# Six more places for gathered rows in a mixture-of-experts decoder layer, an earlier transpose of block 0, and low halves of weights in four pieces

## The chip, the cores and the metric

The kernel runs on one core of one Trainium2 chip. The metric is the device time of one execution in microseconds (us). Three runs of the kernel before gave 477.07, 478.20 and 480.09 us; their median is 478.2 us.

## What is computed

A decoder layer in float32 on 16 sequences of 64 tokens, width 256 (1024 tokens in all): self attention, cross attention, then a feed-forward part with one shared network and 16 experts of which each token uses four. Only the last part matters here:

```python
x = x + attn(layernorm(x), ...)
x = x + xattn(layernorm(x), ctx_2048, ...)
# feed-forward part, xf = layernorm(x) as (1024, 256), E = 16, INTER = 176, TOPK = 4
scores = sigmoid(xf @ gate_w.T)            # biased, two of four groups kept, four experts chosen
w = chosen scores / their sum              # cw: (1024, 16), zero where not chosen
h = silu(einsum('td,edh->teh', xf, w1)) * einsum('td,edh->teh', xf, w3)
y = einsum('teh,ehd,te->td', h, w2, cw)
z = silu(xf @ sw1) * (xf @ sw3) @ sw2      # shared network
x = x + y + z
```

## The kernel before

The feed-forward part starts at about 264 us of the profiled span. It has three stages.

**Shared stage** (to about 325 us). Eight tiles of 128 tokens go through the shared network: `z_first(i)` (two products on TensorE), silu and product on ScalarE and VectorE, `z_transposed(i)`, `z_second(i)` (the product with sw2 into the bank `ps_z`), and `z_added(i)` on VectorE, which adds it to the residual `X`. In the gaps VectorE works out the routing: which token rows each block of 128 rows takes (`row_source`, semaphore s_src), where its results go (`row_target`, s_dst), and which expert a block belongs to (`block_owner`, turned into a column of the weight store, `block_weights`, s_owner, L1414 to L1421).

**Block stage** (about 325 to 454 us). The chosen rows form NB = 47 blocks of 128 rows, sorted by expert, with the owner looked up at run time (`value_load`). A block `b` goes through this chain:

- POOL (GpSimd) issues `rows_in(b)`, L905 to L909, an indirect DMA that gathers 128 rows of 1 KB from `token_rows` in DRAM into one of `ring` = 9 places: three of `rows_in`, two of `f_xn`, two of `xq`, two halves of `wx`. This is called the gather of b here.
- TensorE transposes the rows (`rows_T`, L1745 to L1758) into `ps_x[b % 2]`, which is `ps_outT` or `ps_y`; `ps_outT` is also the bank `ps_z` of the shared stage. ScalarE copies the high half (`x_high`, L1078), VectorE subtracts for the low half (`x_low`, L1445).
- `up(b)`, `gated_T(b)`, `down(b)` on TensorE with `silu`, `h_high` on ScalarE and `gated`, `h_low` on VectorE between them. Each product is three matmuls (high by high, high by low, low by high, `split3`, L124 to L126). The program writes them for all engines as one pipeline: step i holds up(i), gated_T(i-1), down(i-2), rows_T(i+2).
- ScalarE copies the result into one of three `rows_out` buffers (`rows_ready`, L1090 to L1094); for b >= 3 it first waits until the DMA that emptied that buffer has landed. As ScalarE works in order, the copies, silus and casts behind it wait too.
- POOL issues `rows_out(b)`, L911 to L916, an indirect DMA that writes 128 rows to `expert_rows` in DRAM. This is called the scatter of b here.

POOL's order is 9 gathers, then for each b: scatter b, gather b + 9 (the last nine scatters have no gather behind them). VectorE also makes the low halves of the experts' weights (`weight_low(e)`, one subtraction of 128 x 1216 with both inputs in SBUF, L237): experts 1 to 3 before the block stage, expert 4 + i at the end of step i, so twelve of them in steps 0 to 11. ScalarE makes the high halves (L230), expert 8 + i at the end of step i.

**Final stage** (about 454 to 474.6 us). SP (the DMA queue that SyncE issues) reads `expert_rows` back, VectorE adds them to `X` with the routing weights, SP writes the output.

The store of weights is one SBUF region, slot(e) = (15 - e) * SLOT with SLOT = 2432 columns, high half first, low half second; the raw weights land where the low half will be. Experts 12 to 15 take columns 0 to 9728, which the shared stage uses until its end, so SP loads them after `f_down` has counted eight tiles (L842 to L844).

Of the kernel before, what the change touches and what calls it, by code (L numbers as in the profile page):

```python
# [60 lines left out]

def slot(e):
    return (E - 1 - e) * SLOT
# [462 lines left out]
def attention_phase(nc, com, X, QR, KR, V, ident, staged, s_qk, s_vb, mask, ident_b, d, tab, rows, out_d):  # L526
# [10 lines left out]
    with ExitStack() as ctx:  # L537
# [44 lines left out]
        ring = len(row_slots)  # L582
        xT = [late(f"rows_T_{n}", [P, 2, D], F32R) for n in ("hi", "lo")]
# [141 lines left out]
        b_in = [k.sem(f"b_rows_in{i}") for i in range(ring)]  # L725
# [17 lines left out]
        def transposed(g):  # L743
# [6 lines left out]
            return [(banks[kc], [x[:, kc, tok] for x in com.xnT]) for kc in range(KC)]  # L750

# [31 lines left out]
        def _(sp):  # L783
# [58 lines left out]
            for e in range(12, E):  # L842
                expert(e)
            for r in range(TOPK):  # L844
# [11 lines left out]
        def _(pool):  # L856
# [48 lines left out]
            def rows_in(b):  # L905
                if b >= ring:
                    pool.wait_ge(b_xT, b - ring + 1)
                nc.gpsimd.indirect_dma_start(  # L908
                    out=row_slots[b % ring], out_offset=None, in_=tab,  # L909
                    in_offset=bass.IndirectOffsetOnAxis(ap=src_i[:, 1, b:b + 1], axis=0)).then_inc(b_in[b % ring], 16)  # L910
# [10 lines left out]
            for b in range(ring):  # L921
                rows_in(b)
            pool.wait_ge(s_dst, 1)
            for b in range(NB):
                rows_out(b)
                if b + ring < NB:
                    rows_in(b + ring)

        @block.scalar
        def _(act):  # L930
# [141 lines left out]
            z_high(NT - 1)  # L1072

            def x_high(b):
# [3 lines left out]
                nc.scalar.copy(xT[0][:, b % 2, :], ps_x[b % 2][:, 0:D]).then_inc(b_xhi, 1)  # L1078
# [16 lines left out]

            x_high(0)
# [14 lines left out]
        def _(dve):  # L1111
# [153 lines left out]
            def weight_low(e):  # L1265
                expert_low(nc.vector, dve, com, e, com.s_wlo)
# [153 lines left out]
            nc.vector.tensor_scalar(owner_i[:], owner[:], float(-SLOT), float(E * SLOT), ALU.mult, ALU.add  # L1420
# [6 lines left out]
            z_added(NT - 1)  # L1427
# [13 lines left out]
            def x_low(b):  # L1441
# [3 lines left out]
                nc.vector.tensor_tensor(xT[1][:, b % 2, :], ps_x[b % 2][:, 0:D], as_f32(xT[0][:, b % 2, :]),  # L1445
                                        ALU.subtract).then_inc(b_xlo, 1)

            weight_low(3)
            x_low(0)
            x_low(1)  # L1450
            for i in range(NB + 1):
# [6 lines left out]
                if DVE_FIRST + i < E:  # L1458
                    weight_low(DVE_FIRST + i)
# [15 lines left out]
        def _(pe):  # L1475
# [269 lines left out]
            z_second(NT - 1)  # L1745

            def rows_T(b):
                pe.wait_ge(b_in[b % ring], 16 * (b // ring + 1))
                if b >= 2:
                    pe.wait_ge(b_xlo, b - 1)  # L1750
                elif b == 0:
                    pe.wait_ge(z_add, NT)
                else:
                    pe.wait_ge(s_dst, 1)
                for kc in range(KC):
                    last = nc.tensor.transpose(ps_x[b % 2][:, kc * P:(kc + 1) * P],
# [156 lines left out]
```

## Time and profile before

| what | value |
|---|---|
| time of three runs, median | 478.2 us (477.07 to 480.09) |
| time of the profiled execution | 476.38 us |
| its span, first to last instruction | 474.6 us |
| busy share of the span | PE 83%, PEld 74%, VectorE 73%, POOL 45%, ScalarE 41% |
| first gather issued | 312.6 us |
| first up product of a block | 326.9 us |
| first scatter issued | 333.5 us |
| last gather issued | 439.3 us |
| last scatter issued | 453.7 us |

PE is TensorE's matmuls, PEld its weight loads, which overlap them. The span is the time of the profiled execution less 1.8 us that lie outside the first and last instruction. Busy shares are averages over stages that are limited by different things, so the block stage has to be read by itself. In a timeline row stand the start, the duration, the engine, the line, the operation, output <- inputs, shapes, the number of instructions merged, and in brackets the idle time of the engine before it with what ended it. "issue" there means that nothing that the profile shows was waited for.

### The profile page before, as it was taken

How to read it: one execution, taken by the hardware profiler on the slowest of the kernel's cores; microseconds unless marked ns; L12 is line 12 of the kernel's file. 1: busy time of each engine (PE TensorE's matmuls, PEld its weight loads, DVE VectorE, ACT ScalarE, POOL GpSimd, SP SyncE). 2: the span in 40 equal slices, each digit the busy share in tenths (PEclk: the TensorE clock that was granted, in tenths of full speed). 3: DMA queues.
4: the chain of work that ended last, by engine and by line, in shares of the span. 5: the costliest groups of instructions: out<-in, count | busy, mean ns of one | idle time of the engine just before them, and what ended most of it. 6: DMA issues, size and time to landing. Idle time of an engine off the chain costs nothing.

```text
span 474.6 us, 8385 instructions
## 1 busy us (share of the span) xinstructions
PE 395.9 (83%) x2515; PEld 348.9 (74%) x2515; DVE 345.3 (73%) x735; ACT 193.0 (41%) x466; POOL 214.3 (45%) x204
## 2 busy tenths in 40 slices
PE   1999996779999999999996777897988889988810
PEld 0788884679998898988884567796877788887700
DVE  6999999367778898888967899977965543443437
ACT  2211121334455563655644353244943444544400
POOL 4299995032423231332311200053787777777520
PEclk9999998989999999999999787899989999999965
DMA  4342203464355252510107170029322233323267
GB/s 144 133 135 68 84 31 77 104 156 112 81 115 113 49 115 52 118 36 0 41 5 301 44 256 0 1 65 400 114 69 87 91 102 100 77 67 83 56 211 231
DMA packets 39715, 48.92 MB, mean 103 GB/s; under 512 B 22172, under 2 KB 30751, under 8 KB 39424
## 3 DMA queue, kind: packets, MB, share of 16 engines
q1 hardware_dynamic: 35168, 38.10, 27.7%
q0 software_dynamic: 4512, 10.37, 7.5%
q8 instruction: 19, 0.31, 0.3%
q14 instruction: 16, 0.13, 0.1%
HBM read 29.57 MB, written 8.26 MB: 80 GB/s over the span
## 4 chain that ended last, share of the span: by engine, by line
PE 44%; DVE 19%; issue 6%; POOL 5%; DMA 4%; ACT 2%; DVEq 0%; SPq 0%; ACTq 0%; POOLq 0%
PE ps_outT L1508 4%; PE ps_scores L1486 4%; PE ps_scores L124 3%; PE ps_y L124 2%; PE ps_scores L125 2%; PE ps_scores L126 2%; DMA expert_rows<-rows_out,row_target 2%; PE ps_y L125 2%; PE ps_y L126 2%; PE ps_x_scores L124 2%; PE ps_probsT L1496 2%; DMA ranked_rows<-expert_rows 2%; DVE probabilities L1151 2%; DVE row_max L1147 2%; PE ps_x_out L1539 2%
## 5 line engine op out<-in xcount | busy, mean ns | idle before, releaser
L860 POOL TENSOR_TENSOR probabilities<-probabilities,row_inv 128x512 f32<-128x512 f32 x32 | 33.4, 1044 | 113.1 <-DVE row_inv L1159 113.1
L914 POOL DMA_INDIRECT expert_rows<-rows_out,row_target x47 | 50.4, 1072 | 25.1 <-issue 12.8
L933 ACT ACTIVATE probabilities<-probabilities 128x512 f32<-128x512 f32 x32 | 20.2, 631 | 64.8 <-DVE probabilities L1151 64.8
L124 PE MATMUL ps_y<-wo_hi,out_T_hi 128*128 128x256 f32 x128 | 40.2, 314 | 0.0
L908 POOL DMA_INDIRECT rows_in<-token_rows,row_source x17 | 19.1, 1124 | 44.3 <-DVE row_source L1409 39.4
L125 PE MATMUL ps_y<-wo_lo,out_T_hi 128*128 128x256 f32 x128 | 36.1, 282 | 0.0
L126 PE MATMUL ps_y<-wo_hi,out_T_lo 128*128 128x256 f32 x128 | 36.0, 281 | 0.0
L1486 PEld LDWEIGHTS ps_scores<-k_blocks,q_tile 128*128 128x128 f32 x256 | 34.8, 197 | 1.7
L1147 DVE TENSOR_REDUCE row_max<-ps_scores 128x8 f32<-128x512 f32 x32 | 21.9, 685 | 18.2 <-PE ps_scores L1486 18.0
L1508 PE MATMUL ps_outT<-probs_T,v_blocks 128*128 128x256 f32 x128 | 33.8, 386 | 1.3 <-DVE out_T_lo L1128 1.3
L1486 PE MATMUL ps_scores<-k_blocks,q_tile 128*128 128x128 f32 x256 | 34.6, 279 | 0.0
L1128 DVE TENSOR_TENSOR out_T_lo<-ps_outT,out_T_hi 128x512 fp32r<-128x512 f32 x32 | 22.0, 689 | 15.5 <-ACT out_T_hi L946 15.4
L124 PE MATMUL ps_transposed<-xnT_hi,w_hi 128*128 128x512 f32 x80 | 31.5, 394 | 0.0
L125 PE MATMUL ps_transposed<-xnT_lo,w_hi 128*128 128x512 f32 x80 | 31.4, 392 | 0.0
L126 PE MATMUL ps_transposed<-xnT_hi,w_lo 128*128 128x512 f32 x80 | 31.3, 391 | 0.0
L1445 DVE TENSOR_TENSOR rows_T_lo<-ps_outT,rows_T_hi 128x256 fp32r<-128x256 f32 x24 | 10.2, 424 | 27.0 <-ACT rows_T_hi L1078 26.9
L1445 DVE TENSOR_TENSOR rows_T_lo<-ps_y,rows_T_hi 128x256 fp32r<-128x256 f32 x23 | 9.7, 423 | 26.2 <-ACT rows_T_hi L1078 26.2
L402 ACT CAST w_hi<-w_raw 128x512 fp32r<-128x512 f32 x12 | 7.5, 622 | 46.8 <-PE ps_transposed L126 41.1
L124 PEld LDWEIGHTS ps_y<-wo_hi,out_T_hi 128*128 128x128 f32 x128 | 24.3, 190 | 2.7 <-issue 2.3
L1508 PEld LDWEIGHTS ps_outT<-probs_T,v_blocks 128*128 128x128 f32 x128 | 21.9, 191 | 4.3 <-issue 2.2
L125 PEld LDWEIGHTS ps_y<-wo_lo,out_T_hi 128*128 128x128 f32 x128 | 24.4, 190 | 0.4
L126 PEld LDWEIGHTS ps_y<-wo_hi,out_T_lo 128*128 128x128 f32 x128 | 24.3, 190 | 0.0
(305 smaller groups left out, 1301.9 us busy)
## 6 DMA issues: line engine op xcount, KB each, us to landing
expert_raw<-in_experts SPq DMA_DIRECT2D x16, 608.0 KB, 7.1
q_tile<-q_rotated SPq DMA_DIRECT2D x64, 128.0 KB, 2.4
ranked_rows<-expert_rows SPq DMA_DIRECT2D x4, 1024.0 KB, 7.0
w_raw<-in_wqk SPq DMA_DIRECT2D x10, 256.0 KB, 2.8
v<-in_wo SPq DMA_DIRECT2D x2, 1024.0 KB, 5.3
k_blocks<-k_rotated SPq DMA_DIRECT2D x64, 32.0 KB, 1.9
v_blocks<-v SPq DMA_DIRECT2D x32, 64.0 KB, 2.2
x<-in_x SPq DMA_DIRECT2D x4, 256.0 KB, 3.6
```

Source lines behind the costliest of these rows:

```text
L124: pe.matmul(out, w[0][w_sl], x[0][x_sl], start=first, stop=False)
L125: pe.matmul(out, w[0][w_sl], x[1][x_sl], start=False, stop=False)
L126: return pe.matmul(out, w[1][w_sl], x[0][x_sl], start=False, stop=last)
L860: nc.gpsimd.tensor_tensor(e, e, bc(ri[:, q % 4, :], 2, SEQ), ALU.mult).then_inc(s_norm, 1)
L908: nc.gpsimd.indirect_dma_start(out=row_slots[b % ring], out_offset=None, in_=tab, in_offset=bass.IndirectOffsetOnAxis(ap=src_i[:, 1, b:b + ...
L914: nc.gpsimd.indirect_dma_start(out=rows, out_offset=bass.IndirectOffsetOnAxis(ap=dst_i[:, b:b + 1], axis=0), in_=yb[:, b % 3, :], in_offse ...
L933: nc.scalar.activation(EX[:, q % 4, :, :], EX[:, q % 4, :, :], ACT.Exp, scale=SCALE).then_inc(s_exp, 1)
L1128: nc.vector.tensor_tensor(lo, ps_o[:].rearrange("p (c s) -> p c s", s=SEQ), as_f32(hi), ALU.subtract).then_inc(s_olo, 1)
L1147: nc.vector.tensor_reduce(mx[:, r % 2, :], part, AX.X, ALU.max).then_inc(s_max, 1)
L1445: nc.vector.tensor_tensor(xT[1][:, b % 2, :], ps_x[b % 2][:, 0:D], as_f32(xT[0][:, b % 2, :]), ALU.subtract).then_inc(b_xlo, 1)
L1486: last = nc.tensor.matmul(ps_s[r % 2][:, x * P:(x + 1) * P], Q[ring][:, gh, m0:m0 + P], KB[ring][:, gh, s, b, :], start=False, stop=x == 3)
L1508: last = nc.tensor.matmul(ps_o[:, x * 2 * P:(x + 1) * 2 * P], VB[ring][:, b, 2 * x + gh, :], PT[:, q % 2, x, :], start=True, stop=True)
```

## The change

- **Places.** A new tile `first_rows` holds six more row places at columns 8192 to 9728 of the weight region. Blocks 0 to 5 use it once; blocks 6 and on use the old ring of nine. POOL issues 15 gathers before the first scatter, and behind scatter b stands gather b + 15, so 32 gathers stand among the scatters where 38 did.
- **Slots.** Experts 12 to 15 change their order in the region, so that expert 15 lies at columns 7296 to 9728, over `first_rows`. SP waits for the transposes of six blocks before it loads expert 15. The address of a block's weights takes three more small operations on VectorE.
- **Block 0.** Its transposes stand in front of the last shared product `z_second(7)`, in the bank `ps_y`, and block 1 takes `ps_outT` after the last `z_added`. VectorE's `x_low(0)` moves ahead of `z_added(7)` and `weight_low(3)`. TensorE's wait for the owners moves behind both transposes.
- **Low halves.** `weight_low` of experts 4 to 15 is written as four subtractions of 304 columns.

```diff
+TURN = E - EARLY
...
 def slot(e):
-    return (E - 1 - e) * SLOT
+    return (E - 1 - e if e < TURN else e - TURN) * SLOT
...
+        first_rows = nc.alloc_sbuf_tensor_at("first_rows", [P, 6, D], F32, offset=com.base + 4 * 8192)
+        ahead = first_rows.shape[1]
+        def rows_at(b):
+            return first_rows[:, b, :] if b < ahead else row_slots[(b - ahead) % ring]
...
-            for e in range(12, E):
+            for e in range(12, E - 1):
                 expert(e)
+            sp.wait_ge(b_xT, ahead)
+            expert(E - 1)
...
             def rows_in(b):
-                if b >= ring:
+                if b >= ahead + ring:
                     pool.wait_ge(b_xT, b - ring + 1)
...
-            for b in range(ring):
+            for b in range(ahead + ring):
                 rows_in(b)
             pool.wait_ge(s_dst, 1)
             for b in range(NB):
                 rows_out(b)
-                if b + ring < NB:
-                    rows_in(b + ring)
+                if b + ahead + ring < NB:
+                    rows_in(b + ahead + ring)
...
+            def weight_low(e, parts=1):
+                dve.wait_ge(com.s_whi, e + 1)
+                n = W_E // parts
+                for j in range(parts):
+                    hi = slice(slot(e) + j * n, slot(e) + (j + 1) * n)
+                    lo = slice(slot(e) + W_E + j * n, slot(e) + W_E + (j + 1) * n)
+                    last = nc.vector.tensor_tensor(com.W[:, lo], com.raw[e][:, j * n:(j + 1) * n],
+                                                   as_f32(com.W[:, hi]), ALU.subtract)
+                last.then_inc(com.s_wlo, 1)
...
-            nc.vector.tensor_scalar(owner_i[:], owner[:], float(-SLOT), float(E * SLOT), ALU.mult, ALU.add
+            turned = tmp[0:1, 0:NB]
+            then(nc.vector.tensor_scalar(turned, owner[:], 2.0, float(-1 - E - TURN), ALU.mult, ALU.add))
+            then(nc.vector.scalar_tensor_tensor(turned, owner[:], TURN + 0.5, turned, ALU.is_ge, ALU.mult))
+            then(nc.vector.tensor_tensor(turned, turned, owner[:], ALU.subtract))
+            nc.vector.tensor_scalar(owner_i[:], turned, float(SLOT), float(E * SLOT), ALU.mult, ALU.add
...
+            x_low(0)
+            z_added(NT - 1)
             weight_low(3)
-            x_low(0)
...
-                    weight_low(DVE_FIRST + i)
+                    weight_low(DVE_FIRST + i, 4)
...
             z_transposed(NT - 1)
-            z_second(NT - 1)
...
-            pe.wait_ge(s_owner, 1)
             rows_T(0)
+            z_second(NT - 1)
             rows_T(1)
+            pe.wait_ge(s_owner, 1)
```

(The lines of the kernel after are numbered higher by 3 at its head and by up to 26 at its end: L914 becomes L929, L908 becomes L923, L237 becomes L1286 for the low halves, L1756 becomes L1781, L124 becomes L127.)

On POOL, from the first gather to the second scatter, there stood before:

```order
L908 DMA rows_in<-token_rows,row_source 128x256 [waits e_sources,f_token_rows]
L908 DMA rows_in<-token_rows,row_source 128x256 x2
L908 DMA f_xn<-token_rows,row_source 128x256 x2
L908 DMA xq<-token_rows,row_source 128x256 x2
L908 DMA wx<-token_rows,row_source 128x256 x2
L914 DMA expert_rows<-rows_out,row_target 4096x256 [waits b_rows_ready,e_targets]
L908 DMA rows_in<-token_rows,row_source 128x256 [waits b_rows_transposed]
L914 DMA expert_rows<-rows_out,row_target 4096x256 [waits b_rows_ready]
```

and now:

```order
L923 DMA first_rows<-token_rows,row_source 128x256 [waits e_sources,f_token_rows]
L923 DMA first_rows<-token_rows,row_source 128x256 x5
L923 DMA rows_in<-token_rows,row_source 128x256 x3
L923 DMA f_xn<-token_rows,row_source 128x256 x2
L923 DMA xq<-token_rows,row_source 128x256 x2
L923 DMA wx<-token_rows,row_source 128x256 x2
L929 DMA expert_rows<-rows_out,row_target 4096x256 [waits b_rows_ready,e_targets]
L923 DMA rows_in<-token_rows,row_source 128x256 [waits b_rows_transposed]
```

Six gathers moved from among the scatters to the front of the first one. On VectorE, at the end of the shared stage and in step 0, there stood before (`x<-ps_outT` is z_added, `experts<-expert_raw_53` the low half of expert 3, `_54` that of expert 4, `rows_T_lo` is x_low):

```order
L1328 TENSOR_TENSOR x<-ps_outT,x 128x256 [waits f_down]
L237 TENSOR_TENSOR experts<-expert_raw_53,experts 128x1216 [waits f_expert_hi]
L1445 TENSOR_TENSOR rows_T_lo<-ps_outT,rows_T_hi 128x256 [waits b_rows_T_hi]
L1445 TENSOR_TENSOR rows_T_lo<-ps_y,rows_T_hi 128x256 [waits b_rows_T_hi]
L1432 TENSOR_TENSOR gated<-ps_scores,silu 128x176 [waits f_gated_transposed,f_silu]
L1445 TENSOR_TENSOR rows_T_lo<-ps_outT,rows_T_hi 128x256 [waits b_up,b_rows_T_hi]
L237 TENSOR_TENSOR experts<-expert_raw_54,experts 128x1216 [waits f_expert_hi]
```

and now:

```order
L1470 TENSOR_TENSOR rows_T_lo<-ps_y,rows_T_hi 128x256 [waits b_rows_T_hi]
L1350 TENSOR_TENSOR x<-ps_outT,x 128x256 [waits f_down]
L1286 TENSOR_TENSOR experts<-expert_raw_53,experts 128x1216 [waits f_expert_hi]
L1470 TENSOR_TENSOR rows_T_lo<-ps_outT,rows_T_hi 128x256 [waits b_rows_T_hi]
L1457 TENSOR_TENSOR gated<-ps_scores,silu 128x176 [waits f_gated_transposed,f_silu]
L1470 TENSOR_TENSOR rows_T_lo<-ps_y,rows_T_hi 128x256 [waits b_up,b_rows_T_hi]
L1286 TENSOR_TENSOR experts<-expert_raw_54,experts 128x304 [waits f_expert_hi]
L1286 TENSOR_TENSOR experts<-expert_raw_54,experts 128x304 x3
```

The low half of block 0's rows moved in front of two instructions, and the low half of expert 4 became four instructions, as did the eleven after it.

## Rows read from the trace of the kernel before

**Rows 1.** waits, 315 to 474 us: engine, line, what it waited for, total, times, longest
```profile
ACT rows_out L1094 <- DMA expert_rows<-rows_out,row_target: 54.2, 35, 3.0
DVE rows_T_lo L1445 <- ACT rows_T_hi L1078: 53.1, 36, 3.2
...
POOL expert_rows L914 <- ACT rows_out L1094: 12.3, 5, 8.3
```

**Rows 2.** timeline of POOL: start us, duration us, line, operation, idle before it
```profile
312.63 1.20 POOL L908 DMA_INDIRECT rows_in<-token_rows,row_source  x1 [39.43 <-DVE row_source L1409]
...
324.21 0.95 POOL L908 DMA_INDIRECT wx<-token_rows,row_source  x1 [0.30 <-issue]
333.45 1.02 POOL L914 DMA_INDIRECT expert_rows<-rows_out,row_target  x1 [8.30 <-ACT rows_out L1094]
...
336.20 1.98 POOL L914 DMA_INDIRECT expert_rows<-rows_out,row_target  x1 [0.30 <-issue]
338.49 1.91 POOL L908 DMA_INDIRECT rows_in<-token_rows,row_source  x1 [0.30 <-issue]
```

**Rows 3.** busy POOL in two stretches of the block stage (us, busy, count of instructions)
```profile
333.45:362.31 28.86, 23.98 (x16) 0.94 0.24 75
362.31:440.57 78.26, 59.96 (x60) 1.00 0.31 87
```

**Rows 4.** timeline of DVE: low halves in one piece beside those POOL rows
```profile
333.62 1.42 DVE L237 TENSOR_TENSOR experts<-expert_raw,experts 128x1216 fp32r<-128x1216 f32 x1
...
335.87 1.42 DVE L237 TENSOR_TENSOR experts<-expert_raw,experts 128x1216 fp32r<-128x1216 f32 x1
337.20 0.34 DVE L1432 TENSOR_TENSOR gated<-ps_scores,silu 128x176 f32<-128x176 f32 x1
337.45 0.42 DVE L1438 TENSOR_TENSOR gated_T_lo<-ps_x_queries,gated_T_hi 128x256 fp32r<-128x256 f32 x1
...
338.13 1.42 DVE L237 TENSOR_TENSOR experts<-expert_raw,experts 128x1216 fp32r<-128x1216 f32 x1
```

**Rows 5.** timeline of PE, full clock: first matmul of three up products in a row
```profile
390.92 0.42 PE L124 MATMUL ps_scores<-experts,rows_T_hi 128*128 x1 [1.30 <-issue]
...
393.04 0.41 PE L124 MATMUL ps_x_scores<-experts,rows_T_hi 128*128 x1
...
395.65 0.42 PE L124 MATMUL ps_scores<-experts,rows_T_hi 128*128 x1 [0.25 <-issue]
```

**Rows 6.** timeline of PE at the end of the stage: first matmuls of up products
```profile
439.53 0.42 PE L124 MATMUL ps_x_scores<-experts,rows_T_hi 128*128 x1 [0.27 <-issue]
...
442.03 0.42 PE L124 MATMUL ps_scores<-experts,rows_T_hi 128*128 x1
...
445.44 0.42 PE L124 MATMUL ps_x_scores<-experts,rows_T_hi 128*128 x1 [1.03 <-DVE rows_T_lo L1445]
...
447.77 0.42 PE L124 MATMUL ps_scores<-experts,rows_T_hi 128*128 x1 [0.18 <-issue]
```

**Rows 7.** timeline of PE at the hand-over: block 0 transposed, then multiplied
```profile
325.32 0.41 PE L1756 MATMUL ps_outT<-ident,rows_in 128*128 128x128 f32 x2 [0.61 <-DVE x L1328]
...
326.94 0.40 PE L124 MATMUL ps_scores<-experts,rows_T_hi 128*128 128x352 f32 x1 [0.99 <-DVE rows_T_lo L1445]
```

**Rows 8.** timeline of DVE: small routing operations and what follows them
```profile
311.31 0.21 DVE L1408 TENSOR_SCALAR row_source<-ps_y 128x48 int32<-128x48 f32 x1 [2.64 <-PE ps_y L1729]
311.56 0.19 DVE L1409 TENSOR_SCALAR row_source<-row_source 128x48 int32<-128x48 int32 x1
...
316.15 0.40 DVE L1328 TENSOR_TENSOR x<-ps_outT,x 128x256 f32<-128x256 f32 x1
```

**Rows 9.** timeline of PE: block 5 transposed
```profile
336.91 0.38 PE L1756 MATMUL ps_outT<-ident,xq 128*128 128x128 f32 x2
```

**Rows 10.** instructions on the tile expert_raw: ns least/median/most, first and last start
```profile
L230 ACT CAST experts<-expert_raw x16: 1208/1217/1241, 276.6 to 344.7; 128x1216 fp32r<-128x1216 f32 x16
...
DMA to landing us min/median/max: 3.8/7.1/9.4
```

More of the change, by code:

```diff
@@ L724, in attention_phase @@
         z_add = k.sem("z_added")
-        b_in = [k.sem(f"b_rows_in{i}") for i in range(ring)]
+        b_in = [k.sem(f"b_rows_in{i}") for i in range(ahead + ring)]
         b_xT = k.sem("b_rows_transposed")
@@ L750, in transposed, with landing @@
             return [(banks[kc], [x[:, kc, tok] for x in com.xnT]) for kc in range(KC)]
+        def landing(b):
+            if b < ahead:
+                return b_in[b], 1
+            return b_in[ahead + (b - ahead) % ring], (b - ahead) // ring + 1
         def tokens(g):
@@ L905, in rows_in @@
             def rows_in(b):
-                if b >= ring:
+                if b >= ahead + ring:
                     pool.wait_ge(b_xT, b - ring + 1)
                 nc.gpsimd.indirect_dma_start(
-                    out=row_slots[b % ring], out_offset=None, in_=tab,
-                    in_offset=bass.IndirectOffsetOnAxis(ap=src_i[:, 1, b:b + 1], axis=0)).then_inc(b_in[b % ring], 16)
+                    out=rows_at(b), out_offset=None, in_=tab,
+                    in_offset=bass.IndirectOffsetOnAxis(ap=src_i[:, 1, b:b + 1], axis=0)).then_inc(landing(b)[0], 16)
             def rows_out(b):
@@ L1071, in _ @@
                     expert_high(nc, act, com, i)
-            z_high(NT - 1)
             def x_high(b):
@@ L1077, in x_high @@
                     act.wait_ge(b_up, b - 1)
-                nc.scalar.copy(xT[0][:, b % 2, :], ps_x[b % 2][:, 0:D]).then_inc(b_xhi, 1)
+                nc.scalar.copy(xT[0][:, b % 2, :], ps_x[(b + 1) % 2][:, 0:D]).then_inc(b_xhi, 1)
             def silu(b):
@@ L1094, in rows_ready @@
                 nc.scalar.copy(yb[:, b % 3, :], ps_b[b % 2][:, 0:D]).then_inc(b_y, 1)
+            z_high(NT - 1)
             x_high(0)
@@ L1426, in _ @@
             z_tile(7)
-            z_added(NT - 1)
             def gated(b):
@@ L1744, in _ @@
             z_transposed(NT - 1)
-            z_second(NT - 1)
             def rows_T(b):
-                pe.wait_ge(b_in[b % ring], 16 * (b // ring + 1))
+                sem, n = landing(b)
+                pe.wait_ge(sem, 16 * n)
                 if b >= 2:
@@ L1751, in rows_T @@
                 elif b == 0:
+                    pe.wait_ge(s_dst, 1)
+                else:
                     pe.wait_ge(z_add, NT)
-                else:
-                    pe.wait_ge(s_dst, 1)
                 for kc in range(KC):
-                    last = nc.tensor.transpose(ps_x[b % 2][:, kc * P:(kc + 1) * P],
-                                               row_slots[b % ring][:, kc * P:(kc + 1) * P], ident[:])
+                    last = nc.tensor.transpose(ps_x[(b + 1) % 2][:, kc * P:(kc + 1) * P],
+                                               rows_at(b)[:, kc * P:(kc + 1) * P], ident[:])
                 last.then_inc(b_xT, 1)
```

6 lines of the change are left out of this document (2 added, 4 removed).

## The prediction

> **What bounds the kernel now.** The busy shares give TensorE 83% of the span, and in the block stage it is busy most of the time; so I first read what it could do alone. Where nothing holds it, one up product starts 2.12 us after the last (390.92 to 393.04), and the next, which is held, 2.61 us after that [rows 5]. The stage has 47 blocks, so it could take 100 us. The waits say what holds it: ScalarE's copy into `rows_out` waited 54.2 us in 35 places for a scatter to land, and VectorE's `rows_T_lo` waited 53.1 us behind ScalarE [rows 1]. This is one chain: a scatter is late, ScalarE stands in front of its copy, and the next high half, silu and cast stand behind it.
>
> Why are scatters late? POOL's timeline shows one indirect DMA after another with 0.30 us between them once the first scatter has started, and an idle time of 8.30 us in front of that first scatter, when nine gathers were issued and no result was ready [rows 2]. The stretches give its pace. From scatter 8 (362.31) to scatter 38 (440.57) 60 instructions, so 30 pairs of scatter and gather, take 78.26 us: 2.61 us a pair, 1.00 us busy each [rows 3]. That is more than TensorE's 2.12, so POOL is the bound. From scatter 0 to scatter 8 (16 instructions) it is slower: 28.86 us, 23.98 busy, which is 23.98 - 16 x 1.00 = 8.0 us more than the same instructions cost later [rows 3].
>
> Those 8.0 us lie beside VectorE's low halves. The low half that starts at 335.87 ends at 337.29; the scatter that starts at 336.20 ends at 338.18, 0.89 later. The low half of 338.13 ends at 339.55, the gather of 338.49 at 340.40, 0.85 later. The scatter of 333.45, which started 0.17 before a low half (333.62), took 1.02 [rows 2, 4]. So a POOL DMA that starts under a low half waits for its end and then needs 0.85; one that has started is not held, and the low half isn't either (1.42 in all three).
>
> Behind the last gather (scatter 38, 440.57) POOL has slack and TensorE is the bound: up products at 439.53, 442.03, 445.44, 447.77 [rows 6]. The final stage isn't touched.
>
> **Part 1, six more places.** The same 94 DMAs are issued; six gathers move from behind the first scatter into the 8.30 us before it. Gather 8 ends at 324.21 + 0.95 = 325.16 [rows 2]. Six more at 0.97 + 0.30 are 7.6 us; one meets the undivided low half of expert 3 (up to 0.9), two or three meet a piece (0.4 together, part 2). Scatter 0 then starts at 325.16 + 0.30 + 7.6 + 1.3 = 334.4, 0.9 later than 333.45. From there 32 pairs stand where 38 did. Before: 333.45 + 38 x 2.61 + 8.0 = 440.6, which is the trace's 440.57. After: 334.4 + 32 x 2.61 = 417.9, plus the holds of part 2.
>
> The six blocks that no longer cost POOL a pair still cost TensorE 2.12 each, 12.7 us. What follows then is as before from scatter 38 on: I let TensorE catch up in the same way (8.24 us for three blocks, [rows 6]) and end the same. So of the six gathers moved only 6 x (2.61 - 2.12) = 2.9 us is gained, less the 0.9 of the late scatter 0: -2.0.
>
> **Part 2, four pieces.** From [rows 4]: 176 columns take 0.25 from start to start (337.20 to 337.45), 1216 take 1.33 (335.87 to 337.20), so 1.04 ns a column and 0.07 fixed. A low half in four is 1216 x 1.04 + 4 x 0.07 = 1.53, 0.20 more. VectorE's step goes from 2.26 (335.87 to 338.13, [rows 4]) to 2.46, still under POOL's 2.61, so the 12 x 0.20 are hidden by POOL's pace; without that cover they would cost 2.4. What the pieces do to POOL, the trace doesn't show. Lower bound of a hold: nothing, if POOL always comes between. Upper bound: the whole 1.53, if it never does. I take "the port is free at each piece's end": a DMA that starts under a piece waits half of 0.38, 0.2. Ten low halves (steps 2 to 11) beside twenty DMAs, of which 1.53/2.8 = 55% start under one, give 11 x 0.2 = 2.2 us in place of 8.0: -5.8. I take this value because the held DMAs ended 0.85 to 0.89 after the low half, which is no more than a free DMA (0.97) less its first tenth: POOL lost no time in getting in.
>
> The Trainium skill has a rule here (SBUF — State Buffer, section "Who interferes with whom"): a VectorE instruction with two SBUF inputs contends with a GpSimd instruction that reads SBUF, and for the lock on the shared pair of ports issue order decides who blocks, for the whole instruction. By that, the holds agree with the rows above, but a piece issued behind a started DMA would wait for it as well; that is rival 2.
>
> **Part 3, block 0 and the addresses.** Now block 0 is transposed at 325.32 and multiplied at 326.94, 0.99 of it a wait for `rows_T_lo` [rows 7]. Moved forward, this wait goes: up(0) could start about 1.2 earlier. Against it stand three more chained operations on VectorE, 0.25 each (311.31 to 311.56), in front of a z_added at 316.15 for which the shared stage waits: +0.75 at most [rows 8]. Net up to 0.5 earlier or 0.3 later. Neither reaches the end: scatter 0 waits for POOL (334.4), and its result is ready before 333.45 already. Cost and gain 0; if POOL weren't the cover, -0.5 to +0.3. The wait of SP for six transposes holds only expert 15's load and the read-back far behind it. Block 5 is transposed at 336.91 [rows 9]; a load lands 7.1 us after issue, at most 9.4 [rows 10]: 344 to 346.4. ScalarE's last cast now starts at 344.7 [rows 10], a step of 2.6 later in the new kernel if POOL holds the steps as I think. So 0, at worst 1.7 us.
>
> **The sum.** Scatter 32: 417.9 + 2.2 = 420.1. Plus 12.7 = 432.8, against 440.57: -7.8 us. The profiled execution's span becomes 474.6 - 7.8 = 466.8, its time 476.38 - 7.8 = 468.6. The three runs' median is 1.8 above that execution, which gives 470.4; I say 470.
>
> **Rivals.**
> 1. *Pieces keep POOL out.* VectorE starts a piece before the last has ended (337.20 against 337.29, [rows 4]), so the port may pass from piece to piece. A hold is then as before plus 0.1 to 0.2, about 1.0. Three or four fall on the added gathers (scatter 0 at 336.6 to 337), eight on the pairs: 337 + 83.5 + 8.2 + 12.7 = 441.4, +0.8: 477 to 479. Against it: POOL got in at once at an end. For it: no row shows POOL between two such instructions.
> 2. *VectorE is held (ends slower).* If each piece can be stopped by a running DMA, each step has two DMAs of 0.97 in it: VectorE's step is 2.46 + 1.94 = 4.4, and twelve are 53 us; VectorE's step 0 begins some half a step behind the up product of 326.94 [rows 7], at about 328, so they end at 381. From block 10 on 22 pairs (57.4) and 12.7 follow: 451.5 against 440.57, about +11: 489. It decides above 3.5 us a step, that is 1.0 us of hold; below that it only eats the gain. Against it: the low half beside the scatter of 333.45 took 1.42 like the others [rows 2, 4].
> 3. *The six places alone.* If both rivals' effects are half there, -2 to -4: 474 to 476. And if no hold is left and scatter 0 isn't late, -10.9: 467.
>
> **Chances.** Forecast (with -5 to -11 around it) 0.68; rival 1 with rival 3's half case 0.25; rival 2 0.07. The forecast's own range is 467 to 473; execution to execution adds 1.5. Eight times in ten needs part of rival 1: 465.5 to 478. About 1% is what a measurement of this kernel can tell from no change. Faster by over 1% is the forecast and a little of the half case, 0.71; within 1% 0.22; slower 0.07.
>
> **What would show it.** Fifteen gathers in front of scatter 0, and it at 334 to 335 (near 337: rival 1). POOL's DMAs beside low halves at 1.0 to 1.4, none near 2. The pieces near 0.4 us each; 1 us and more is rival 2. Scatter 32 near 420, and from there up products every 2.1 to 2.2. ScalarE's wait for scatters falls from 54 to about 25. If TensorE's pace behind scatter 32 is 2.6 and not 2.1, something other than POOL held it, and 3 us of the gain are gone.

## The result, and the profile after

| | before | after |
|---|---|---|
| median of 16 runs | 477.1 us (474.65 to 480.19) | 474.34 us (471.18 to 476.74) |
| ratio to before, 95% interval | 1 | 0.9927 (0.9900 to 0.9955) |
| span of the profiled execution | 474.6 us | 473.7 us |
| first gather issued | 312.6 | 313.4 |
| scatter 0 / scatter 1 issued | 333.5 / 336.2 | 334.7 / 340.2 |
| scatter 8 / scatter 32 | 362.3 / 425.0 | 361.5 / 426.7 |
| last scatter issued | 453.7 | 452.6 |
| ScalarE's copies waiting for a scatter to land | 54.2 us, 35 times | 33.3 us, 23 times |

0.9927 is 3.5 us of 477.1 (2.1 to 4.8), under half of the 7.8 us that were forecast and, by the whole interval, within 1% of no change. The 16 runs of before also put it at 477.1 and not at the 478.2 from which the forecast of 470 was taken. The fourteen profiled executions differ in more than the kernel. The first gather falls anywhere between 312.6 and 316.0 us in the fourteen traces of this study; nothing ahead of it was changed, so from here on times are counted from it. The granted clock of TensorE, averaged over the execution, was 0.942 in the profiled execution of after, the lowest of its sixteen (475.52 us), and 0.955 in the one of the same kernel run again (e12 below, 472.13 us). So wherever a trace is held against after, the one of e12 is given beside it.

The waits of after, from 315 to 474 us (columns as in [rows 1]):

```profile
DVE rows_T_lo L1470 <- ACT rows_T_hi L1092: 39.6, 35, 3.9
ACT rows_out L1108 <- DMA expert_rows<-rows_out,row_target: 33.3, 23, 3.5
...
POOL expert_rows L929 <- ACT rows_out L1108: 10.9, 10, 1.4
...
POOL rows_in L923 <- ACT rows_out L1108: 3.2, 1, 3.2
```

ScalarE's wait for scatters fell from 54.2 to 33.3 us (forecast: about 25). But the last row is new: POOL itself waited, at a gather. Its timeline, against [rows 2]:

```profile
332.92 1.28 POOL L923 DMA_INDIRECT wx<-token_rows,row_source  x1 [0.30 <-issue]
334.69 1.02 POOL L929 DMA_INDIRECT expert_rows<-rows_out,row_target  x1 [0.49 <-issue]
338.93 0.98 POOL L923 DMA_INDIRECT rows_in<-token_rows,row_source  x1 [3.22 <-ACT rows_out L1108]
340.22 2.18 POOL L929 DMA_INDIRECT expert_rows<-rows_out,row_target  x1 [0.30 <-issue]
342.70 2.11 POOL L923 DMA_INDIRECT rows_in<-token_rows,row_source  x1 [0.30 <-issue]
345.11 1.01 POOL L929 DMA_INDIRECT expert_rows<-rows_out,row_target  x1 [0.30 <-ACT rows_out L1108]
346.42 1.06 POOL L923 DMA_INDIRECT rows_in<-token_rows,row_source  x1 [0.30 <-PE ps_outT L1781]
...
377.36 1.01 POOL L929 DMA_INDIRECT expert_rows<-rows_out,row_target  x1 [0.30 <-issue]
380.81 0.97 POOL L923 DMA_INDIRECT xq<-token_rows,row_source  x1 [2.44 <-PE ps_y L1781]
```

Fifteen gathers stand before scatter 0, as forecast. Then comes gather 15, and behind it scatter 1. `rows_in(15)` goes into the place of block 6 and waits for `b_xT` to reach 15 - 9 + 1 = 7. Block 6 was transposed here (TensorE):

```profile
338.28 0.38 PE L1781 MATMUL ps_y<-ident,rows_in 128*128 128x128 f32 x2
```

Gather 15 starts at 338.93, 0.27 behind its end. The profile names ScalarE's copy as releaser, but that copy belongs to the scatter in the queue; by the code it is the transposes. Result 1 had been ready since 336.4 (its copy: 336.03 + 0.37); scatter 1 left 3.8 us after that. At 380.81 the same wait came back: a scatter issued at 369.47 let its buffer go late, ScalarE stood for 3.54 us, TensorE behind it, and then POOL behind TensorE:

```profile
374.41 0.37 ACT L1108 COPY rows_out<-ps_scores 128x256 f32<-128x256 f32 x1 [3.54 <-DMA expert_rows<-rows_out,row_target]
```

This second wait has another cause beside the first. TensorE had stood for 2.17 us before 375.81 and for 1.02 us before 378.05, and from 377.7 to 381.0 its granted clock was 0.50, the 1.2 GHz level (columns: us, PE busy and count, granted clock, DMA share, GB/s; then the transposes that released POOL, and the same two kinds of transpose a few us later at the 2.4 GHz level):

```profile
374.00:377.60 3.60, 1.22 (x6) 1.00 0.23 76
377.70:381.00 3.30, 2.95 (x13) 0.50 0.24 79
```

```profile
378.05 0.69 PE L1803 MATMUL ps_x_queries<-ident,gated 128*128 128x128 f32 x2 [1.02 <-DVE gated L1457]
379.91 0.63 PE L1781 MATMUL ps_y<-ident,xq 128*128 128x128 f32 x2
...
383.76 0.38 PE L1803 MATMUL ps_x_queries<-ident,gated 128*128 128x128 f32 x2
384.69 0.39 PE L1781 MATMUL ps_y<-ident,wx 128*128 128x128 f32 x2
```

From the first of these transposes to the end of the other it took 2.49 us at the low level and 1.32 at the high one, so about 1.2 us of this wait of 2.44 is the clock (an estimate from these rows). The wait of gather 15 lies in a stretch with a granted clock of 1.00. POOL's other waits, in after (0.74 at 422.81) and in e12 (1.27 at 365.18), also fall in or behind stretches at 0.50 (418.7 to 421.9, and 363.2 to 366.4). Before had such a stretch too, from 352.0 to 355.4, but there POOL was behind and didn't stand.

The stretches of POOL, against [rows 3], are scatters 0 to 8, 8 to 32 and the rest:

```profile
334.69:361.50 26.81, 19.02 (x16) 1.00 0.35 111
361.50:426.69 65.19, 48.00 (x48) 0.95 0.31 86
426.69:453.64 26.95, 14.80 (x15) 0.98 0.20 58
```

In the first, POOL's busy time fell from 23.98 to 19.02 for the same sixteen instructions: fewer and shorter holds, of which the experiments on the pieces tell more. In the second, 24 pairs took 65.19 us, 2.72 a pair and not 2.61. In the last, TensorE sets the pace: up products from block 38 (428.65) to block 46 (446.73) stand 2.26 apart in the mean, three of the eight steps at 2.12 to 2.14.

### The profile page after: what moved, and what is told of

The parts are those of the page before. It is cut to its first block, busy times and chain, and to the rows that moved or that the text cites. A ratio compares the mean times of both kernels' runs of the same rounds, so it can differ in the third digit from the quotient of the medians.

```text
span 473.7 us, 8432 instructions
## 1 busy us (share of the span) xinstructions
PE 396.9 (84%) x2515; PEld 347.8 (73%) x2515; DVE 349.9 (74%) x774; ACT 194.6 (41%) x466; POOL 209.8 (44%) x204
## 4 chain that ended last, share of the span: by engine, by line
PE 42%; DVE 21%; issue 6%; POOL 5%; DMA 4%; ACT 2%; DVEq 0%; POOLq 0%; ACTq 0%
PE ps_outT L1534 4%; PE ps_scores L1512 4%; DMA expert_rows<-rows_out,row_target 3%; PE ps_scores L127 3%; PE ps_y L127 2%; PE ps_scores L128 2%; PE ps_scores L129 2%; PE ps_y L128 2%; PE ps_y L129 2%; PE ps_probsT L1522 2%; POOL expert_rows L929 2%; DVE x L1497 2%; PE ps_x_scores L127 2%; DVE probabilities L1166 2%; DVE row_max L1162 2%
## 5 line engine op out<-in xcount | busy, mean ns | idle before, releaser
L929 POOL DMA_INDIRECT expert_rows<-rows_out,row_target x47 | 48.6, 1033 | 22.4 <-issue 11.5
L127 PE MATMUL ps_y<-wo_hi,out_T_hi 128*128 128x256 f32 x128 | 40.2, 314 | 0.0
L1143 DVE TENSOR_TENSOR out_T_lo<-ps_outT,out_T_hi 128x512 fp32r<-128x512 f32 x32 | 22.0, 689 | 15.5 <-ACT out_T_hi L961 15.4
L127 PE MATMUL ps_transposed<-xnT_hi,w_hi 128*128 128x512 f32 x80 | 31.8, 398 | 0.0
L127 PEld LDWEIGHTS ps_y<-wo_hi,out_T_hi 128*128 128x128 f32 x128 | 24.3, 190 | 2.7 <-issue 2.3
L1286 DVE TENSOR_TENSOR experts<-expert_raw,experts 128x304 fp32r<-128x304 f32 (+1 forms) x52 | 25.1, 541 | 0.0
L923 POOL DMA_INDIRECT first_rows<-token_rows,row_source x6 | 6.4, 1064 | 41.6 <-DVE row_source L1431 40.1
L459 DVE TENSOR_TENSOR q_tile<-ps_transposed,cos_sin 128x1024 f32<-128x1024 f32 x20 | 23.6, 1216 | 1.1 <-PE ps_transposed L129 1.0
```

Source lines behind the costliest of these rows:

```text
L127: pe.matmul(out, w[0][w_sl], x[0][x_sl], start=first, stop=False)
L459: last = nc.vector.tensor_tensor(pr[a].rearrange("p m (b s) -> p m b s", s=SEQ), bc(ps[:, a, :].rearrange("p (b s) -> p b s", s=SEQ), 1, 2 ...
L929: nc.gpsimd.indirect_dma_start(out=rows, out_offset=bass.IndirectOffsetOnAxis(ap=dst_i[:, b:b + 1], axis=0), in_=yb[:, b % 3, :], in_offse ...
L1143: nc.vector.tensor_tensor(lo, ps_o[:].rearrange("p (c s) -> p c s", s=SEQ), as_f32(hi), ALU.subtract).then_inc(s_olo, 1)
L1286: last = nc.vector.tensor_tensor(com.W[:, lo], com.raw[e][:, j * n:(j + 1) * n], as_f32(com.W[:, hi]), ALU.subtract)
```

## The experiments

Holds: the time by which POOL's DMAs from scatter 0 on lasted longer than 1.00 us, summed. Idle: POOL's gaps between scatters 0 and 32 less the 0.31 that is always there, whatever ended them. The scatter columns count from the first gather. All but the ratio are from the POOL timeline of one profiled execution each; the two of after differ by 2.3 us at scatter 32, so a difference of that size between two of these traces tells nothing of the kernels. e1 to e4 ran on one chip and e5 to e12 on another, each beside runs of before.

```
                            ratio to before       idle holds  sc.0   sc.1   sc.32   sc.46
before                      1                      0.0  8.7   20.8   23.6   112.4   141.1
after                       0.9927 0.9900-0.9955   5.5  3.6   21.3   26.8   113.3   139.3
e12 after again             0.9920 0.9884-0.9955   4.2  2.7   21.3   26.9   111.0   136.7
e1  gathers 3 later         0.9905 0.9874-0.9936   3.4  5.2   21.3   23.8   109.5   135.8
e2  after, low halves whole 0.9957 0.9924-0.9989   0.5  5.8   23.8   28.3   113.2   138.1
e3  pieces only             0.9960 0.9927-0.9994   0.0  6.5   21.0   24.2   110.5   138.9
e4  places only             0.9965 0.9933-0.9997   1.3  5.7   23.0   27.9   112.9   138.5
e5  pieces set apart        0.9875 0.9832-0.9918   4.1  2.6   21.7   27.5   111.4   137.4
e6  1 later + set apart     0.9853 0.9811-0.9895   1.0  3.1   21.7   24.2   107.9   134.4
e7  block 0 at its old place 0.9947 0.9919-0.9974  4.2  3.0   22.7   28.0   112.8   138.7
e8  no late gathers         0.9568 0.9504-0.9631  27.2  4.1   21.9   24.5    94.7   122.4
e9  wait one block longer   1.0086 1.0049-1.0123  15.4  1.7   21.3   29.3   121.3   147.1
e10 gathers 1 later         0.9888 0.9853-0.9923   1.6  5.2   21.3   23.8   110.2   136.6
e11 as e10, whole           0.9929 0.9902-0.9957   0.0  5.1   23.8   26.1   110.8   137.3
```

### The order of the gathers: e1, e9, e10

Theory 1: gather b + 15 waits for block b + 6, and ready scatters stand behind it. Rival A: the landings of scatters and the three `rows_out` buffers hold the stage whatever POOL does. e1 moves the gathers three scatters back:

```diff
-                if b + ahead + ring < NB:
-                    rows_in(b + ahead + ring)
+                if b >= 3 and b - 3 + ahead + ring < NB:
+                    rows_in(b - 3 + ahead + ring)
```

> The kernel after, with its gathers three scatters later: 15 gathers first, then scatters 0, 1, 2, and gather b + 12 behind scatter b from b = 3 on. Theory 1 (gather b + 15 waits until block b + 6 is transposed, and the scatters stand behind it: 3.2 us before scatter 1 in the trace of after, 2.4 us once more near 380): scatter 1 starts near 336 to 337, no idle time of POOL over 1 us before 420, and the time falls by 3 to 6 us below after. Rival A (the landing of scatters and the three rows_out buffers hold ScalarE whatever POOL does): no change, within 1 us of after. Rival B (VectorE's pieces hold POOL): no change either, and DMAs of 2 us stay beside the pieces.

472.99 us, 0.9905. Scatter 1 starts 2.5 us behind scatter 0, where after had 5.5:

```profile
334.34 1.02 POOL L929 DMA_INDIRECT expert_rows<-rows_out,row_target  x1 [0.49 <-issue]
336.85 1.00 POOL L929 DMA_INDIRECT expert_rows<-rows_out,row_target  x1 [1.49 <-ACT rows_out L1108]
339.27 0.98 POOL L929 DMA_INDIRECT expert_rows<-rows_out,row_target  x1 [1.42 <-ACT rows_out L1108]
341.71 0.99 POOL L929 DMA_INDIRECT expert_rows<-rows_out,row_target  x1 [1.45 <-ACT rows_out L1108]
343.00 1.48 POOL L923 DMA_INDIRECT rows_in<-token_rows,row_source  x1 [0.30 <-issue]
```

The cause of that gap is shown. In the trace scatter 32 comes 3.8 us earlier than in after, but only 1.5 us earlier than in e12. But the expectation missed twice: POOL now idles three times for 1.4 us, for results that aren't ready, in holes where a gather would have fitted; and the gain over after is 1.0 to 1.4 us and not 3 to 6, with a ratio that is not separated from that of after. Rival B isn't excluded by this run either: four DMAs of 2.13 to 2.16 us stood beside the pieces, and the holds were 5.2 us. In e10 the shift is one scatter:

```diff
+                if b >= 1 and b - 1 + ahead + ring < NB:
+                    rows_in(b - 1 + ahead + ring)
```

> The kernel after with gather b + 14 behind scatter b, pieces side by side as in after: the order of the gathers alone. POOL idles 1 to 2 us between scatters 0 and 32 (5.5 in after, 1.0 with the pieces set apart), scatter 32 at 108 to 110 us from the first gather (113.3 in after); 2 to 4 us faster than after. Setting the pieces apart is then worth what is left to 470.7 us, at most 1 us. If the order alone brings under 1 us, the pieces' places were what helped.

472.01 us, 0.9888, idle 1.6 as expected, scatter 32 at 110.2. After on the same chip (e12, below) had 473.17: 1.2 us by the medians and 1.5 by the ratios, less than the 2 to 4 expected, and the intervals overlap. So I asked the other way round, with the wait made longer (e9):

```diff
-                    pool.wait_ge(b_xT, b - ring + 1)
+                    pool.wait_ge(b_xT, b - ring + 2)
```

> The kernel after with one block more in the wait of a gather that refills the ring: gather b + 15 waits until block b + 7 is transposed (b + 6 in after). Dose and answer: if that wait is what POOL loses its time to, the idle time before scatter 1 grows from 3.2 to about 5.5 us, idle time of POOL comes back at several later places, and the kernel is 3 us or more slower than after. If the wait is covered (the ring never runs full where it matters): within 1 us of after.

482.13 us, 1.0086: 9.0 us slower than after on the same chip by the medians, 7.9 by the ratios, and slower than before. The first idle time grew from 3.22 to 5.64 us, by one block, and the whole idle time to 15.4:

```profile
337.30 1.02 POOL L929 DMA_INDIRECT expert_rows<-rows_out,row_target  x1 [0.49 <-issue]
343.96 1.00 POOL L923 DMA_INDIRECT rows_in<-token_rows,row_source  x1 [5.64 <-ACT rows_out L1108]
```

One unit more in this wait, which no row of before shows because there it was always met, costs 8 to 9 us. Part of that may come by way of the clock: in this trace it was 0.50 from 352.2 to 355.2 and from 383 to 386, ahead of waits of 2.06 us (354.70) and 4.05 us (387.14). That is the cost of one unit more. What the wait costs as it stands in after is another question: e10 and e1, which relieve it, give back 1.0 to 1.5 us, with intervals that overlap those of after. By the code, the wait in after stands just at its limit: gather b + 15 needs block b + 6, TensorE transposes that in step b + 4, and ScalarE can hold step b + 5 for scatter b. Rival A is decided by e8.

### What TensorE does alone: e8

```diff
-                if b + ahead + ring < NB:
-                    rows_in(b + ahead + ring)
...
-                pe.wait_ge(sem, 16 * n)
+                if b < ahead + ring:
+                    pe.wait_ge(sem, 16 * n)
```

> The kernel after without the 32 gathers that stand among the scatters; blocks from 15 on are computed from rows that already lie in the ring, so the part that fetches their own rows is left out. This shows what TensorE does when POOL has only scatters. If POOL is the bound as forecast: blocks every 2.1 to 2.2 us from block 12 on (2.45 to 2.5 in the steps with low halves), last scatter near 430, time 450 to 455. If something else (landings of scatters, loads of addresses on TensorE, VectorE) holds the blocks at 2.6 too, the time stays above 465.

457.36 us. A gather and three scatters of 2.05 to 2.23 us stand at the start, and then, with only scatters in POOL's queue, each waits for its result and TensorE runs at the pace of [rows 5]:

```profile
400.39 0.41 PE L127 MATMUL ps_scores<-experts,rows_T_hi 128*128 x1
...
402.50 0.41 PE L127 MATMUL ps_x_scores<-experts,rows_T_hi 128*128 x1
...
404.61 0.41 PE L127 MATMUL ps_scores<-experts,rows_T_hi 128*128 x1
```

2.11 a block. ScalarE's copies waited over 1 us for a landing only once, so the landings and the three buffers don't hold the stage whatever POOL does: rival A falls. The last scatter left at 435.7 and not near 430, and the time is 457.36 and not 450 to 455: the first eight blocks cost 2.46 each and the early DMAs were held. The edit takes away POOL's time for the gathers and their transfers together and doesn't part them; but in before and in e3 POOL's queue stood idle for 0.0 us between scatters 0 and 32. So POOL's queue is the bound of the stage there, and the 2.9 us term of the forecast (six blocks at TensorE's pace in place of POOL's) rests on a pace that is real.

### The pieces: e2, e3, e11, e5

e2 is after with `weight_low(DVE_FIRST + i)`, e11 is e10 with the same line, e3 is before with nothing but the four pieces.

> The kernel after with the low halves of experts 4 to 15 in one subtraction again; everything else as after. Theory 1: POOL idles for the same 3 us before scatter 1; the pieces gain little at first and some later, so this is 1 to 4 us slower than after, with six to ten DMAs of POOL at 1.7 to 2.2 us. If the pieces bring nothing (the port passes from piece to piece): same as after within 1 us. If VectorE's longer step is what took the gain: faster than after by 1 to 2 us.

475.5 us, 0.9957, about 1.4 us slower than after, intervals overlapping. In its trace three of the last gathers were held, and scatter 0 left 2.5 us later than in after:

```profile
331.25 1.98 POOL L923 DMA_INDIRECT xq<-token_rows,row_source  x1 [0.30 <-issue]
333.53 1.94 POOL L923 DMA_INDIRECT wx<-token_rows,row_source  x1 [0.30 <-issue]
335.78 1.94 POOL L923 DMA_INDIRECT wx<-token_rows,row_source  x1 [0.30 <-issue]
338.02 2.04 POOL L929 DMA_INDIRECT expert_rows<-rows_out,row_target  x1 [0.30 <-issue]
```

The holds took the place of the time in which after had idled (0.5 against 5.5; 4.2 in e12). So it seems that the two losses cover each other, which would be why neither mend alone shows its size.

> The kernel before with nothing changed but the low halves of experts 4 to 15 in four subtractions. If the pieces free the port, POOL's first eight pairs fall from 28.9 us to 23 to 25, and as POOL is the bound from scatter 0 on, the whole time falls by 3 to 6 us, more than after has. If the port passes from piece to piece: no change or up to 2 us slower.

476.07 us, 0.9960: 1.9 us, not 3 to 6. Here POOL never idles, so the pieces are seen by themselves:

```profile
337.64 1.53 POOL L908 DMA_INDIRECT rows_in<-token_rows,row_source  x1 [0.30 <-issue]
339.48 2.17 POOL L914 DMA_INDIRECT expert_rows<-rows_out,row_target  x1 [0.30 <-issue]
341.95 2.11 POOL L908 DMA_INDIRECT rows_in<-token_rows,row_source  x1 [0.30 <-issue]
344.37 2.19 POOL L914 DMA_INDIRECT expert_rows<-rows_out,row_target  x1 [0.30 <-issue]
346.86 2.11 POOL L908 DMA_INDIRECT rows_in<-token_rows,row_source  x1 [0.30 <-issue]
349.28 1.19 POOL L914 DMA_INDIRECT expert_rows<-rows_out,row_target  x1 [0.31 <-issue]
```

Five holds lasted through the pieces that were left, as if there were no cut. From scatter 0 to scatter 8 this kernel took 26.7 us where before took 28.9, and the same 2.2 us stands between the two at scatter 46. e11:

> As the last one, with low halves in one subtraction: what the pieces are worth when POOL doesn't idle. Holds behind scatter 0 of 6 to 8 us in place of 3 to 5, two or three held gathers before it (scatter 0 at 23.8 in place of 21.3 us from the first gather): 3 to 5 us slower than with pieces. If the pieces bring nothing here either: within 1 us.

473.71 us, 0.9929 against 0.9888 with the pieces: 1.7 us, less than the 3 to 5 expected, intervals just overlapping. The three comparisons give 1.4, 1.9 and 1.7 to 2.0 us for the pieces; only that of e3 is clear of no change. e5 sets them apart:

```diff
                 if i < NB:
                     gated(i)
+                piece(i, 0)
                 if i >= 1:
                     h_low(i - 1)
+                piece(i, 1)
                 if i + 2 < NB:
                     x_low(i + 2)
-                if DVE_FIRST + i < E:
-                    weight_low(DVE_FIRST + i, 4)
+                piece(i, 2, 3)
```

> The kernel after with the four pieces of a low half set apart: one behind gated, one behind h_low, two behind x_low, so that instructions that read PSUM lie between them. The traces so far show two kinds of holds: POOL freed at the end of a piece (0.1 to 0.3 us), or only at the end of all four (1.1 us), the latter in a row where POOL starts 0.33 to 0.37 us behind the first piece. Theory: with other work between the pieces no hold is over 0.8 us; the holds behind scatter 0 fall from 3.3 us to under 2 and the time by 0 to 2 us against after. If the holds don't depend on the neighbours: as after. The idle 3 us before gather 15 stays in either case.

472.37 us, 0.9875. In the traces of e5 and e6 no DMA beside pieces lasted over 1.56 us. In the eight traces with four pieces side by side, 71 DMAs started in the first 1.15 us of a low half; 46 were not held or were let in at the end of the first, second or third piece, and 25 only at the end of the fourth. The sum of the holds, though, is 2.6 in e5 (under 2 was expected) against 3.6 and 2.7 in the two traces of after: more of them, each shorter. So what is gained by the places of the pieces isn't shown by the holds of one trace, and though e5 is 2.1 us faster than e12 by the ratios, its interval reaches into those of both runs of after.

### The places and block 0: e4, e7

e4 has the six places alone (block 0 and the low halves as before).

> The six more places alone (with the slots, the wait of SP and the address operations that they need), low halves whole, block 0 where it was before. Theory 1: the wait of gather 15 for block 6 and the holds eat the 2 us that the places could bring: between 1 us faster and 3 us slower than before. The forecast's sum gave -2 to 0. If the places carry the measured gain of after: 2.5 us or more faster than before.

474.93 us, 0.9965: 1.7 us faster than before (0.1 to 3.2), at the good end of the forecast's -2 to 0. The expectation put theory 1 at 1 us or less and the places as the whole cause at 2.5 or more; this lies between them and decides neither, but half of the measured gain can come from the places even with their wait. In its trace the first up product comes 16.44 us behind the first `row_source` instruction, against 15.63 in before: the address operations cost 0.8. e7 is after without the move of block 0:

```diff
-            rows_T(0)
             z_second(NT - 1)
-            rows_T(1)
             pe.wait_ge(s_owner, 1)
+            rows_T(0)
+            rows_T(1)
```

> The kernel after with block 0's transposes behind the last shared product again (bank, waits and x_low as before); six places and four pieces stay. The forecast gave this part nothing, as scatter 0 waits for POOL's fifteen gathers. In the trace of after POOL was done with them at 334.20 and the first copy at 333.81, so the cover is only 0.4 us, and then gather 15 waits for block 6, where an earlier start of TensorE counts in full. Expected: 0.3 to 1.2 us slower than after. If the first idle time of POOL has another cause: the same as after.

474.81 us, 0.9947: 1.0 us slower than after by the two ratios and 1.3 slower than e12, intervals overlapping. The trace shows the mechanism. Without the move, POOL waits 2.10 us for the first result where after waited 0.49:

```profile
335.34 0.95 POOL L923 DMA_INDIRECT wx<-token_rows,row_source  x1 [0.30 <-issue]
338.40 1.02 POOL L929 DMA_INDIRECT expert_rows<-rows_out,row_target  x1 [2.10 <-ACT rows_out L1108]
342.36 1.01 POOL L923 DMA_INDIRECT rows_in<-token_rows,row_source  x1 [2.94 <-ACT rows_out L1108]
```

### Both mends, and after again: e6, e12

e6 is the shift of e10 with the pieces of e5.

> Both mends at once: gather b + 14 behind scatter b (from b = 1) so that scatter 1 doesn't stand behind a gather that waits for block 6, and the pieces set apart. If both of these ate the forecast gain, POOL idles under 1.5 us between scatter 0 and scatter 2, holds are under 2 us, scatter 32 starts 107 to 109 us behind the first gather (113.3 in after, 112.4 before) and the time is 469 to 472, 1.2 to 1.8% below before. If late landings of scatters are what limits the stage, scatter 32 stays at 112 or more and the time within 1 us of after.

470.66 us, 0.9853 (0.9811 to 0.9895), 7.0 us below before and the fastest full kernel of the study; its interval lies just below the one of after's sixteen runs and overlaps that of e12 a little. Scatter 32 came 107.9 us behind the first gather (111.0 in e12). The forecast had it at 420.1 - 312.6 = 107.5. By the ratios, e6 is 1.0 us below e5 and 1.7 below e10 (for the last, at most 1 was expected). One expectation missed: holds of 3.1 us, not under 2. Its first scatters:

```profile
335.10 1.33 POOL L929 DMA_INDIRECT expert_rows<-rows_out,row_target  x1 [1.14 <-ACT rows_out L1108]
337.59 1.27 POOL L929 DMA_INDIRECT expert_rows<-rows_out,row_target  x1 [1.17 <-ACT rows_out L1108]
339.35 1.25 POOL L923 DMA_INDIRECT rows_in<-token_rows,row_source  x1 [0.48 <-ACT rows_out L1108]
340.89 1.52 POOL L929 DMA_INDIRECT expert_rows<-rows_out,row_target  x1 [0.30 <-issue]
```

> The kernel after itself, beside the three others on one chip, so that they can be held against it. 473 to 475 us; in its profile POOL idles about 3 us before gather 15 again, and again somewhere later when a scatter lands late.

473.17 us, 0.9920; 3.25 us idle before gather 15, and 1.27 us near 365. It ties e9 to e11 to after on one chip. The 2.95 us of net waiting before gather 15 (2.92 in after) are the part of the idle time that both traces have; the rest was 2.6 in after and 1.3 here, in or behind stretches at the 1.2 GHz level.

## Why the prediction was wrong

- **What bounds the kernel: held.** POOL's pair of 2.61 us stood back to back in before, and e8 shows TensorE's 2.11.
- **Part 1, the step that failed.** "After: 334.4 + 32 x 2.61" prices the gathers among the scatters as if POOL never had to wait. The prediction counted the instructions that moved and left out the wait that each carries, `b_xT`, though the change makes it later: a gather behind scatter b waited for block b to be transposed before, and waits for block b + 6 now. POOL's idle time between scatters 0 and 32 was 5.5 us in the trace of after and 4.2 in that of e12, 2.9 of them before gather 15 in both; the forecast had 0. The rest came in or behind stretches at half the clock, for which the forecast had no term either. The list of what would show each step right or wrong named no idle time either.
- **Part 1, the rest: held.** Scatter 0 at 21.3 us from the first gather, forecast 21.8. From scatter 32 to the last 26.0 us in after and 25.6 in e12, where before took 28.7: -2.7 and -3.1, forecast -2.9.
- **Part 2, mis-sized.** Holds of 3.6 us in after (2.7 in e12, 8.7 before, by one count), forecast 2.2. By one count that is 5.1 and 6.0 us saved, forecast 5.8; but part of it is luck, as POOL stood idle beside the low half of 337.43 to 339.05 and had nothing there to be held. Where only the pieces were changed (e3), the holds fell by 2.2 us and the time by 1.9. The step that failed here is "the port is free at each piece's end": for 25 of 71 DMAs it was not, and rival 1 was right for these. VectorE's cost of the pieces was sized well: its step went to 2.45, forecast 2.46.
- **Part 3, the cover was not there.** "Neither reaches the end": POOL had finished its gathers 0.49 us before scatter 0, and in e7 it waited 2.10. The start itself came within the forecast: from `row_source` to the first up product 15.80 us, before 15.63, so 0.2 later, of -0.5 to +0.3. That is 0.8 for the address operations (forecast at most 0.75) less 0.65 for block 0 (16.45 in e7; forecast about 1.2). The load of expert 15 held nothing.
- **The sum.** At scatter 32 the forecast was 107.5 us from the first gather; after had 113.3, of which 5.5 is idle time, 1.4 more of holds, -0.5 the earlier scatter 0 (6.4 in all, 0.6 more than the difference, which is rounding of 32 pairs and of the base of 1.00). e12 had 111.0, with 4.2, 0.5 and -0.5. With gather and scatter one place apart it is 110.2 (e10), and with the pieces set apart as well 107.9 (e6). In time, after gained 3.5 to 3.8 us of the 7.8. The order of the gathers gives back 1.5 (e10 against e12) or 1.0 (e6 against e5), the places of the pieces 2.1 (e5 against e12) or 1.7 (e6 against e10), and both together 3.2. None of these four is separated from nothing by itself. So the idle time is the largest missing term in the traces, but the gain was lost to both, and how it divides stays open.
- **The rivals.** 2 did not come: beside running DMAs the low halves in four pieces took 1.61 to 1.69 us in all eight traces that have them side by side. The time fell into the "half" case of rival 3, but for a reason that I hadn't written down. That the time also lies in the wide range of 465.5 to 478 is no support for the mechanism. The sum of rival 2 is 381 + 57.4 + 12.7 = 451.1, not 451.5.

The low halves beside POOL in the trace of after, against [rows 4]:

```profile
339.88 1.62 DVE L1286 TENSOR_TENSOR experts<-expert_raw,experts 128x304 fp32r<-128x304 f32 x4
...
342.33 1.62 DVE L1286 TENSOR_TENSOR experts<-expert_raw,experts 128x304 fp32r<-128x304 f32 x4
```

They last 1.62 in each of the twelve steps. The scatter of 340.22 ended 2.18 later, at 342.40, 0.90 behind the end of the fourth piece (341.50); the gather of 346.42 took 1.06. The Trainium skill (SBUF — State Buffer, section "Who interferes with whom") has issue order decide who blocks, for the whole instruction. For VectorE as the first to issue the traces agree. For POOL as the first they don't: its DMAs were running when low halves began (334.69 and 345.11, low halves 0.29 later), and neither these nor any other low half of this trace was held.

## What to carry to other kernels

When instructions move on a queue that works in order, price the waits that they carry as well as their durations, and work out at which step of the other engines each is met; a wait that was always met costs nothing in the trace of before, and one unit more of it cost 8 to 9 us here (e9). More places in a ring bring less if the refill stands in front of work that is ready: here one scatter of distance (e6, e10) took most of POOL's idle time away. Where two losses may cover each other, take both away in one kernel before sizing either. And before one trace is held against another, compare their granted clocks, over all and in the stretch that is read.

## What the runs showed that I had not expected

- A POOL DMA that starts under four low-half pieces side by side is mostly let in at the end of a piece, within 0.5 us, but in 25 of 71 cases only at the end of the last. 23 of these 25 had started 0.29 to 0.39 us behind the first piece, and after each the next DMA starts at about the same offset again (0.30 + 0.85 us behind the end of a low half that recurs every 2.45 us), so they come in rows of up to five. 17 others started between 0.36 and 0.41 and were let in, so the offset alone doesn't decide. What does stays open.
- Scatters usually free their buffer 2.5 us after they start, some after 3.2 to 5.6 (one of e8 after 6.6), and in most traces the last three after 3.2 to 5.9. Between block 10 and those the late ones fall mostly on blocks 11, 17, 22, 27 and 33, in kernels of either kind. The reason stays open.
- The start of the first gather moved by up to 3.3 us between executions of kernels that are the same up to there: a difference of 3 us between two profiled spans says nothing here by itself. Over the eighteen runs of before beside e12 the time goes with the clock: 476.4 to 479.1 us in the eight with a mean granted clock of 0.946 or less, 473.9 to 475.8 in the five with 0.952 or more.
